# Transformer layer on eight cores: the last product as two levels of Strassen, in two passes over the contraction

### What does this kernel compute?

```python
xn = _layernorm(x, axis=-1)                       # x: (8, 2048, 2048) float32
x = x + _L0_attn_ref(xn, Wq, Wk, Wv, Wo) + _L0_ffn_ref(xn, W1, W2, W3)

# _L0_attn_ref: rank 64 scores, one softmax for all heads, so attn @ (xn @ Wv.T @ Wo.T)
attn = softmax(einsum('hr,bir,bjr->bhij', ones(16, 64), xn @ Wq.T, xn @ Wk.T))
return (attn @ v) @ Wo.T

# _L0_ffn_ref: W1, W3: (8192, 2048), W2: (2048, 8192)
hidden = fwht(silu(xn @ W1.T) * (xn @ W3.T))      # Walsh-Hadamard transform over 8192
return hidden @ W2.T
```

### What was edited?

The last product is done by two levels of Strassen in a form with 4 sums on each side (the Winograd form). The outer level's operands are, as before, stored in DRAM by the stages before, where `as_done`, `u_sums`, `fold_sums` and the sums of `linear` now make the four sums of the other form. The inner level is done on chip: the last stage has 28 windows (two halves `kh` of the contraction, seven outer products `ORDER`, two halves of rows `s`). A window loads a left operand of 512 rows x 10 blocks, and every second window a right operand of 10 + 10 blocks x 1024. VectorE makes 4 sums of left quarters (`a_sum`), for every second window 4 sums of right quarters (`b_sum`), and then the inner combinations (`u2`, `u3`, `part`, `final`). Each window has seven inner products of 2 x 10 matmuls. The sums of the two kept quadrants stay in `rq` and `vq`; the two others leave through the three slots of `ot`. x in the first pass, and the first pass's result (`s_p`) in the second, are added by DMA loads with `accum_op` into these tiles, issued by GpSimd. SBUF addresses of the stages before move (`raw`, `w2b`, `wsb`, `usb`, `abuf` and others), and the order of the first loads of `raw` and `w2b` with them.

```diff
--- before.py
+++ after.py
@@ -44,23 +44,18 @@
 WSUM = {1: 0, 2: 1, 5: 2, 6: 3, 7: 4}
-ABLK = {1: 5, 2: 4, 3: 0, 4: 1, 5: 6, 6: 2, 7: 3}
-ATTBLK = {1: 5, 2: 4, 3: 0, 4: 3, 5: 6, 6: 2, 7: 1}
-BBLK = {1: 2, 2: 0, 3: 5, 4: 6, 5: 1, 6: 4, 7: 3}
 NB = HT
 WS_STORE = 4
-DPOS = (3, 5, 2, 4, 1, 6, 7)
-DADD = {3: ((1, 1), (3, 1)), 5: ((1, 1), (0, -1)), 2: ((2, 1), (3, -1)), 4: ((2, 1), (0, 1)),
-        1: ((0, 1), (3, 1)), 6: ((3, 1),), 7: ((0, -1),)}
-DLAST = {5: 1, 4: 2, 6: 3, 7: 0}
-DGRP = (4, 0, 1, 2, 3)
-NGRP = 2 * 7 * 5
-RING = 6
-PAIR = (3, 2, 1, 0)
+ORDER = (1, 2, 6, 7, 4, 5, 3)
+HBLK = {1: 0, 2: 1, 3: 6, 4: 2, 5: 3, 6: 4, 7: 5}
+ATTBLK = {1: 0, 2: 1, 3: 6, 4: 3, 5: 4, 6: 5, 7: 2}
+BBLK = {1: 0, 2: 1, 3: 2, 4: 6, 5: 3, 6: 5, 7: 4}
+NW = 28
+KS = 10
+QUARTERS = ("11", "22", "21", "12")
+NSLOT = 3
 F1_UNITS, F2_UNITS = (2, 61), (64, 124)
...
-    wsb = at("wsb", 152, 14 * 512, BF16)
-    wst = at("wst", 216, 4 * 512, BF16)
-    da = [at(f"da{i}", kb, 8 * 512, BF16) for i, kb in enumerate((212, 168, 0, 24, 48, 72))]
-    db = [at(f"db{i}", kb, 8 * 1024, BF16) for i, kb in enumerate((152, 184, 8, 32, 56, 80))]
-    acc = [at(f"acc{i}", kb, 1024, F32)
-           for i, kb in enumerate([96 + 4 * j for j in range(14)] + [176, 180])]
+    hid = at("hid", 136, 15 * 512, BF16)
+    w2b = at("w2b", 184, 4 * 2048, BF16)
+    t1ev = at("t1ev", 200, 2 * 2048, BF16)
+    t1b = [at(f"t1b{i}", kb, 1024, BF16) for i, kb in enumerate((198, 200, 202))]
+    wsb = at("wsb", 184, 14 * 512, BF16)
+    wst = at("wst", 204, 4 * 512, BF16)
+    at_ = [[at("at00", 178, KS * 512, BF16), at("at01", 0, KS * 512, BF16)],
+           [at("at10", 75, KS * 512, BF16), at("at11", 85, KS * 512, BF16)]]
+    bt = [at(f"bt{i}", kb, KS * 512, BF16) for i, kb in enumerate((168, 198, 188, 35, 10, 45, 55, 65))]
+    st = [at(f"st{i}", kb, KS * 256, BF16) for i, kb in enumerate((20, 25, 30))]
+    rq = [at(f"rq{i}", 96 + 4 * i, 1024, F32) for i in range(8)]
+    vq = [at(f"vq{i}", 128 + 4 * i, 1024, F32) for i in range(8)]
+    u2 = at("u2", 160, 1024, F32)
+    u3 = at("u3", 164, 1024, F32)
+    ot = [at(f"ot{i}", 208 + 4 * i, 1024, F32) for i in range(NSLOT)]
...
-    da_count, counted = [], [0] * RING
-    for n in range(NGRP):
-        counted[n % RING] += 16 if DGRP[n % 5] < 4 else 128
-        da_count.append(counted[n % RING])
+    slots = [dict(zip(("11", "12", "22", "21", "t1", "t2", "t4", "free"), range(8)))]
+    for n in range(1, NW // 2):
+        b = slots[-1]
+        slots.append({"11": b["free"], "12": b["11"], "22": b["12"], "21": b["21"], "t1": b["t2"], "t2": b["t1"],
+                      "t4": b["t4"], "free": b["22"]})
+    def bslot(n, q):
+        return bt[slots[n][q]]
+    def aquarter(w, q):
+        k = 256 * (q in ("21", "22"))
+        return at_[w % 2][q in ("12", "22")][:].rearrange("p (k x) -> p k x", x=512)[:, :, k:k + 256]
+    def ssum(w, q):
+        return st[2] if q == "s4" else st[(w + (q == "s2")) % 2]
+    def which(w):
+        return w // 14, ORDER[(w // 2) % 7], w % 2
+    def prod(w, pos):
+        return 7 * w + pos + 1
+    def region(w, q):
+        return buf({"a": 2, "b": (0, 3)[w % 2], "c": (3, 0)[w % 2], "d": 1}[q])
+    def quad_tile(s, q):
+        return 4 * s + {"11": 0, "12": 1, "21": 2, "22": 3}[q]
+    def otile(w, q):
+        kh, m, s = which(w)
+        return 16 * kh + 8 * (m == 4) + 4 * s + QUARTERS.index(q)
+    def rows(t, quad, s, q):
+        r0 = (quad in ("21", "22")) * 1024 + s * 512 + (q in ("21", "22")) * 256
+        c0 = (quad in ("12", "22")) * 1024 + (q in ("12", "22")) * 512
+        return t[r0:r0 + 256, c0:c0 + 512].rearrange("(t p) x -> p t x", p=128)
+    def fives(w):
+        kh, _, s = which(w)
+        return 7 * (2 * kh + s + 1)
+    def kidx(p):
+        return 20 * (p // 16) + KS * (p // 8 % 2) + 2 + p % 8
+    def aidx(i):
+        return 20 * (i // 4) + KS * (i // 2 % 2) + i % 2
     xt_freed = {}
     for i in range(TT):
...
@@ -379,43 +423,51 @@
             def store_hid(g):
                 p, q = divmod(g, 2)
-                eng.wait_ge(hsum, 3 * (g + 1))
+                eng.wait_ge(hsum, 4 * (g + 1))
                 eng.dma_start(out=hs_rows[q, p], in_=blocks(hid)[:, 1 + 7 * q:8 + 7 * q, :]).then_inc(hid_out[q], 16)
-            def load_group(n):
-                k, i = divmod(n, 5)
-                s, m, g = k // 7, DPOS[k % 7], DGRP[i]
-                slot = n % RING
-                if n == 0:
+            def load_a(w, e):
+                kh, m, s = which(w)
+                t = at_[w % 2][e]
+                if w >= 2:
+                    eng.wait_ge(prod_full, prod(w - 2, 6 if e else 3))
+                for j in range(2):
+                    c = (4 * kh + 2 * e + j) * 128
+                    eng.dma_start(out=cols(t, j, 512), in_=s_as[ATTBLK[m], s * 512:(s + 1) * 512, c:c + 128],
+                                  transpose=True).then_inc(a_in[w % 2][e], 16)
+                p0 = 16 * kh + 8 * e
+                eng.dma_start(out=t[:, 2 * 512:KS * 512].rearrange("p (k x) -> p k x", x=512),
+                              in_=s_hs[HBLK[m], s, :, p0:p0 + 8, :]).then_inc(a_in[w % 2][e], 16)
+            def load_b(n, q):
+                kh, m, _ = which(2 * n)
+                e, c = q in ("21", "22"), q in ("12", "22")
+                k = 20 * kh + KS * e
+                if n >= 1 and q != "11":
+                    eng.wait_ge(prod_full, prod(2 * n - 1, {"12": 0, "22": 1, "21": 2}[q]))
+                if n >= 2 and q == "11":
+                    eng.wait_ge(prod_full, prod(2 * n - 3, 6))
+                eng.dma_start(out=bslot(n, q)[:].rearrange("p (k x) -> p k x", x=512),
+                              in_=s_ws[BBLK[m], :, c * 1:c * 1 + 1, k:k + KS, :].rearrange("p c k x -> p (c k) x")
+                              ).then_inc(b_in[n % 2][q], 16)
+            def store_r(w, q, t0, t1):
+                _, _, s = which(w)
+                eng.dma_start(out=rows(out, "12", s, q)[:, t0:t1, :],
+                              in_=blocks(rq[quad_tile(s, q)])[:, t0:t1, :]).then_inc(r_out, 16)
...
+            load_a(1, 0)
+            load_a(1, 1)
+            load_b(1, "11")
             store_hid(2 * NP - 1)
-            for n in range(2, NGRP):
-                load_group(n)
+            for b in range(2):
+                eng.wait_ge(hid_out[b], 16 * NP)
+            for w in range(NW):
+                n, s = divmod(w, 2)
+                if s == 0 and 1 <= n < NW // 2 - 1:
+                    load_b(n + 1, "11")
+                if s == 1 and n < NW // 2 - 1:
+                    for q in ("12", "22", "21"):
+                        load_b(n + 1, q)
+                if w + 2 < NW:
+                    load_a(w + 2, 0)
+                    load_a(w + 2, 1)
+                if w >= NW - 2:
+                    for q in QUARTERS:
+                        if w < NW - 1 or q != "12":
+                            eng.wait_ge(freed[q], w + 1)
+                            store_r(w, q, 0, 2)
+                        else:
...
+            def add_o(w, q):
+                kh, m, s = which(w)
+                k = otile(w, q)
+                quad = "11" if m == 2 else "21"
+                if kh == 1:
+                    eng.wait_ge(o_st[(k - 16) % NSLOT], 16 * ((k - 16) // NSLOT + 1))
+                eng.dma_start(out=blocks(ot[k % NSLOT]), in_=rows((x, s_p)[kh], quad, s, q),
+                              accum_op=ALU.add).then_inc(o_acc[k % NSLOT], 16)
+            def store_o(w, q):
+                kh, m, s = which(w)
+                k = otile(w, q)
+                quad = "11" if m == 2 else "21"
+                eng.wait_ge(o_acc[k % NSLOT], 16 * (k // NSLOT + 1))
+                eng.dma_start(out=rows((s_p, out)[kh], quad, s, q), in_=blocks(ot[k % NSLOT])).then_inc(o_st[k % NSLOT], 16)
+            def add_q(kh, s, q, tiles, quad, done, before):
+                if kh == 1:
+                    eng.wait_ge(before, 64)
+                eng.dma_start(out=blocks(tiles[quad_tile(s, q)]), in_=rows((x, s_p)[kh], quad, s, q),
+                              accum_op=ALU.add).then_inc(done, 16)
+            for w in range(NW):
+                kh, m, s = which(w)
+                for i, q in enumerate(QUARTERS):
+                    if m == 5:
+                        if q == "11":
+                            eng.wait_ge(freed[q], w + 1)
+                        else:
+                            eng.wait_ge(vr_add, fives(w) - 7 + 1 + 2 * i)
+                        eng.dma_start(out=rows((s_p, out)[kh], "22", s, q),
+                                      in_=blocks(vq[quad_tile(s, q)])).then_inc(v_st[s], 16)
+                        add_q(kh, s, q, rq, "12", r_acc[s], r_st[s])
+                    if m in (2, 4):
+                        eng.wait_ge(freed[q], w + 1)
+                        add_o(w, q)
+                        if m == 4:
+                            add_q(kh, s, q, vq, "22", v_acc[s], v_st[s])
+                        if i:
```

(341 more changed lines are left out.)

182 lines of the change are left out of this document (81 added, 101 removed).

### Where does the old version spend its time?

The page is one execution under the profiler, slowest core; times in us unless marked ns, Lnnn a source line. Parts: engine busy times, 40 slices in busy tenths (PEclk is TensorE's granted clock), DMA queues, the critical chain, the costliest instruction groups (busy, mean ns, idle before and its releaser), DMA issues.

```text
span 3091.1 us, 40725 instructions; the slowest of 8 cores (3084.8 to 3091.1 us)
## 1 busy us (share of the span) xinstructions
PE 3057.9 (99%) x14976; PEld 1356.2 (44%) x14976; DVE 1401.0 (45%) x2181; ACT 775.3 (25%) x979; POOL 110.7 (4%) x213
## 2 busy tenths in 40 slices
PE   7999999999999999999999999999999999999999
PEld 3454344444444444444444444444444444444444
DVE  1446775555555555677676777772112100111111
ACT  1453442333333333243433444330000000000000
POOL 1100000000000000000000000000000000000000
PEclk9999999999999999999999999999999999999999
DMA  9992659887878787578786878767999999886761
GB/s 183 203 214 76 201 197 183 177 165 170 163 172 162 172 161 170 125 187 206 191 196 190 210 190 214 182 175 230 287 295 296 288 310 280 270 263 224 252 230 69
DMA packets 316575, 628.18 MB, mean 203 GB/s; under 512 B 73440, under 2 KB 242400, under 8 KB 289120
## 3 DMA queue, kind: packets, MB, share of 16 engines
q1 hardware_dynamic: 183312, 344.02, 36.1%
q0 software_dynamic: 30096, 143.14, 29.1%
q10 hardware_dynamic: 102976, 138.42, 13.2%
HBM read 532.73 MB, written 204.47 MB: 238 GB/s over the span
## 4 chain that ended last, share of the span: by engine, by line
PE 97%; DMA 2%; DVE 1%; issue 0%; ACT 0%; POOL 0%; DVEq 0%; ACTq 0%; POOLq 0%
PE ps L1283 50%; PE ps L1319 31%; PE ps L1100 7%; PE ps L1174 5%; PE ps L1232 2%; DMA wvab<-wva 1%; DMA s_as<-asb 1%; PE ps L1120 0%; PE ps L1311 0%; PE ps L1206 0%; PE ps L1136 0%; DVE negm L727 0%; DVE wset L712 0%; POOL wob L440 0%; DVE abuf L669 0%
## 5 line engine op out<-in xcount | busy, mean ns | idle before, releaser
L1283 PE MATMUL ps<-xq,wset 128*128 128x512 bf16 x5120 | 1156.4, 379 | 0.9 <-DVE wset L712 0.5
L1319 PE MATMUL ps<-db,da 128*128 128x512 bf16 x4416 | 953.4, 379 | 2.2 <-DVE acc L865 2.2
L1283 PEld LDWEIGHTS ps<-xq,wset 128*128 128x128 bf16 x5120 | 493.8, 98 | 620.3 <-issue 36.9
L1319 PEld LDWEIGHTS ps<-db,da 128*128 128x128 bf16 x4416 | 432.0, 98 | 523.4 <-issue 2.6
L1283 PE MATMUL ps<-xq,raw 128*128 128x512 bf16 x2048 | 484.2, 379 | 0.0
L865 DVE TENSOR_TENSOR acc<-acc,ps 128x1024 f32<-128x1024 f32 x92 | 108.5, 1218 | 789.6 <-PE ps L1319 724.3
L1283 PEld LDWEIGHTS ps<-xq,raw 128*128 128x128 bf16 x2048 | 196.9, 98 | 249.2 <-issue 17.7
L1174 PE MATMUL ps<-bs,xq 128*128 128x512 bf16 x896 | 199.0, 381 | 7.2 <-DMA bs<-s_wb 4.6
L1100 PE MATMUL ps<-wob,wvb 128*128 128x512 bf16 x896 | 196.4, 379 | 0.2 <-DVE bs L541 0.2
L1032 ACT ACTIVATE wst<-ps 128x1024 bf16<-128x1024 f32 x128 | 131.8, 1030 | 121.3 <-PE ps L1232 106.4
L1016 ACT ACTIVATE t1ev<-ps 128x1024 bf16<-128x1024 f32 x128 | 124.0, 1023 | 142.8 <-PE ps L1232 142.8
(11 more groups left out here) (103 smaller groups left out, 1690.9 us busy)
## 6 DMA issues: line engine op xcount, KB each, us to landing
db<-s_ws SPq DMA_DIRECT2D x70, 2048.0 KB, 13.4
raw<-w POOLq DMA_DIRECT2D x64, 1024.0 KB, 11.2
s_hs<-hid SPq DMA_DIRECT2D x64, 896.0 KB, 7.4
s_ws<-wsb ACTq DMA_DIRECT2D x64, 896.0 KB, 6.0
da<-s_hs SPq DMA_DIRECT2D x56, 1024.0 KB, 16.1
w2b<-w POOLq DMA_DIRECT2D x64, 512.0 KB, 15.1
s_t<-t1ev ACTq DMA_DIRECT2D x64, 512.0 KB, 8.6
t1b<-s_t SPq DMA_DIRECT2D x128, 256.0 KB, 6.3
```

What stands on the lines that cost most here:

```text
L1283: mm = eng.matmul(bank(ubank(u, pos)), lhs[:, c * 1024 + d * 128:c * 1024 + (d + 1) * 128], xq[:, XBLK[i] * 8192 + d * 1024 + q * 512:XBLK ...
L1319: mm = eng.matmul(ps[:, PAIR[tt] * 1024 + c * 512:PAIR[tt] * 1024 + (c + 1) * 512], da[slot][:, kk * 512 + tt * 128:kk * 512 + (tt + 1) * ...
```

### What were the times without the change?

| | us |
|---|---|
| median of 3 runs | 3111.12 |
| the runs | 3107.87, 3111.12, 3641.58 |
| span of the profiled execution, slowest core | 3091.1 |
| the other cores' spans | from 3084.8 |
| TensorE busy in the span | 3057.9 (99%) |
| VectorE busy | 1401.0 (45%) |
| ScalarE busy | 775.3 (25%) |
| GpSimd busy | 110.7 (4%) |
| TensorE matmuls | 14976 |

### What happened to the run time?

Slower: a run takes 2.4% more time than it did.

The changed kernel took 3184.39 us in the median of 6 runs (3167.80 to 3636.35), the kernel before 3103.73 us in 6 runs; the ratio is 1.024, 95% interval 1.0204 to 1.0276, so the change made the kernel 2.4% slower. The profiled execution took 3187.02 us, with a span of 3185.3 us. Beside the experiments the kernel before took 3095 us in the mean, against 3102 us here, so a difference in us can be off by some 7 us; each ratio is to the kernel before beside the same runs.

A forecast was written before the change was run, and what follows sets the result against it. The prediction took TensorE to bound the last stage, if it stays fed. From 3111 us it took off 121 us of matmuls and added 25 us (VectorE 10, start 8, slots 7): 3015, stated as 3014 us, range 2990 to 3055.

The forecast's parts named there:

- the three slots: Output slots of the last stage: 7 us allowed, as each load and store must land within about 15 us.
- The strongest way to the other side: Last stage: VectorE's chain ends last in most windows, each losing 3 us; 84 us go, about 3075 us; within 2%: 0.13.
- The saving of matmuls: Last stage: 3920 matmuls instead of 4480 at 0.216 us, so TensorE does 121 us less, if it stays fed.
- VectorE's chain: Last stage: sums and combinations fit, 22.6 us against TensorE's 30.2 per window, but tight at s=1; 10 us allowed.
- The operations' prices: VectorE, last stage: bf16 sums about 1.5 us for 2560 columns, 2.8 for 5120; float32 operations of 1024 columns 1.22 us.
- The start of the stage: Last stage's start: 8 us, for the late-requested lower right operand and first left sums waiting for loads.
- DMA traffic: Last stage: about 211 MB over 846 us, 250 GB/s against 290, so less to carry, though outer product 4 asks more.

### Why was the prediction wrong?

It forecast 3014 us (2990 to 3055), 3.1% less; the kernel became 2.4% slower. In what follows a window is one of the 28 pieces of the last stage, 140 matmuls that need 30.2 us at the full clock. There are seven outer products, each with two windows (s=0 and s=1) in each of two passes. Outer products 2 and 4 are those whose tiles leave through the three output slots. All DMAs of these tiles are issued by GpSimd.

- **The main cause.** The kernel became slower because the two quadrants that leave through three output slots, by accumulating loads and stores, hold up VectorE and through it TensorE. With their 32 loads and 32 stores left out (two quadrants of the output then stay unwritten), and all else kept, the kernel took 3006 and 3009 us, 169 us less than the changed kernel's 3177 us, and about 3% less than the kernel before. TensorE's idle time in the last stage went from 180 to 30 us. Different things make the stream late at its two places.
  - **Around outer product 4, a queue.** There sixteen accumulating loads of 512 KB stand in GpSimd's queue, with `dynamic_dma_scratch_size` at 1024 bytes of each partition. It took one at a time: the second was issued 6.8 us after the first, and all sixteen took 134 us, where two windows have 60. With 2048 bytes the second followed after 0.7 us, outer product 4 with s=1 and the window behind it fell from 68 and 52 us to 53 and 31, and the kernel took 68 us less (ratio 1.0044 against 1.024). With all 64 accumulating loads made plain, and 1024 bytes as before, the kernel took 3075 us, 102 us less (it then leaves out these additions); of the plain loads 36 of 63 were issued before the one ahead of them had landed, and they also landed sooner, 4.0 to 5.2 us against 5.9 to 6.5 for one alone.
  - **Around outer product 2, the slots.** There each slot's tile must be stored before the next can be written. Two windows took 43.8 and 41.0 us. More room left them at 38 and 44 us (slowest core), and plain loads at 32 and 46 (core 0); with eight tiles in place of the three slots, in the first pass alone, they took 30.2 us each, and the kernel took 27 us less.
- **The step that failed.** The prediction allowed 7 us for the three slots, on the ground that a load and a store must each land within about 15 us, as such a load did before the change. The landing was not the problem: the median load into a slot took 7.5 us. The term priced one transfer by its latency. It left out that a slot needs a sum, a free place in the queue, a load and a store one after another, and that sixteen loads pass one queue around outer product 4. The whole stream, which this term stood for, cost 169 us instead of 7, the lower clock included.
- **A term that was missing.** The sum took TensorE's idle time at its length. But each of the fourteen waits of 5.7 us and more also brought the granted clock to 0.50, and it stayed there for 2.8 to 6.0 us of the work behind. Of the 90 us by which the last stage grew, 32 are matmuls at the lower clock. With the stream left out it fell only at the three waits of 6.5 us and more that were left, so it followed the waits.
- **The strongest way to the other side** was named nearly right (accumulating loads that land late and hold up VectorE), but priced evenly, 3 us in each window, at 3075 us. The loss came in a few windows, 38 us in the worst, and was far larger in sum.
- **The saving of matmuls** was right: 3920 instead of 4480, at 0.216 us each 121 us less. The run without the output stream shows the gain in the time.
- **VectorE's chain** was given 10 us, 3 us of it in each of two windows around outer product 5. It was right in kind and small in size: in each pass TensorE waited 1.6 us for the third of VectorE's sums of the right operand, behind the last window of outer product 5, 3.3 us in all. That outer product's own windows took 30.2 us when the output stream was left out. The operations' prices were right (1.48 us forecast as 1.5, and 2.82 as 2.8).
- **The start of the stage** was given 8 us and cost 8.9: TensorE waited 6.5 us for the first left sums, and some matmuls after it ran at the lower clock.
- **DMA traffic** was forecast to have room. The amount was right (209 MB for 211), and on average so was the room (202 GB/s against 290 in the same stretch). But the mean says nothing of a queue that took one accumulating load at a time (6.8 us from the first to the second). With more room in the queue, traffic did come in: the median load into `vq` (sums of the other kept quadrant) took 15.0 us to land against 6.8.
- **Small slips.** The terms add up to 3015 us, and the forecast says 3014. The sum starts from 3111 us, where the mean of the kernel before is 3102 us. Neither bears on the miss.
- **Left over:** 27 us were still lost in the windows of outer product 3 of the first pass without the output stream, nearly all by a wait for the accumulating loads into `rq` (the sums of a quadrant that stays on chip), which share the queue. Whether slots or traffic set the 3109 us with more room is open; moving the stores to ScalarE's queue besides changed nothing there (ratio 1.0076, interval 1.0030 to 1.0121). Nor is it shown how the 102 us of the plain loads divide between room and landing, or what more slots would give around outer product 4.

### What carries over to other kernels?

Where a small ring of buffers is filled, added to and stored, price the whole turn of a buffer, and the number of transfers that must pass one queue between two deadlines; the landing of one load (7.5 us in the median) and the mean DMA rate (202 GB/s against 290 before) hid both here. Look at each place by itself: here one was cured by more slots and not by a wider queue, and the other gained from the wider queue. Follow a late buffer through the engines: here a late store held VectorE for 27.35 us and reached TensorE, by way of VectorE and ScalarE, as a wait of 20.17 us, and the profile named ScalarE. When a change makes TensorE wait for long, add the time that it then works at the lower clock, here 2.8 to 6.0 us at 0.50 behind each wait of 5.7 us and more.

### What did the runs show of the hardware?

With 2048 bytes 46 of the 63 behind the first were issued before that (the pair at outer product 4 0.7 us apart). Of plain loads of the same size 36 of 63 were, with 1024 bytes (the same pair 0.7 us apart). The profile shows the wait for room as "issue" ahead of GpSimd's next DMA: before the loads into `vq` 113 us in total with 1024 bytes and 1.5 us with 2048. Before the loads into `rq` "issue" came to 101 and 136 us, so more room did not shorten that wait.
- The addition on the way made a load slower. Alone, a load of 512 KB landed in 5.9 to 6.5 us accumulating and in 4.0 to 5.2 us plain, over the eight cores. Two issued together landed in 6.4 and 9.6 us accumulating (with 2048 bytes) and in 4.5 and 5.2 us plain (with 1024), on the slowest core of either run.
- After an idle time of 10.7 us TensorE worked at 0.50 for another 5.5 us, and after three waits of 0.8 to 1.7 us it worked at 1.00. The fourteen waits of 5.7 us and more thus cost some 31 us beyond their length.
